# Moving a block's diagonals and output from GpSimd to VectorE in a graph attention kernel

## The diff under test

The diagonals are made by VectorE in four products behind slot (3, 5), and a block's output too: empty rows behind (0, 4), reciprocal and squares of the undivided sums behind (0, 5), their reduction behind (0, 6), two products with the reciprocal behind (1, 0) and (1, 1), and the four output pieces behind (3, 1), with the reciprocal folded into the gain. GpSimd keeps the loads and the root. The first load waits for five chunks of x instead of three.

```diff
-    SAVE_AT, TANH_AT = (2, 3), 41
+    SAVE_AT, TANH_AT = (2, 3), 39
...
-            pool.wait_ge(x_in[2], 16)
+            pool.wait_ge(x_in[4], 16)
             load(0, 12)
             pool.wait_ge(mx_ok, 1)
             G.partition_all_reduce(mxg[:, 0:3], mx[:, 0:3], P, RMAX).then_inc(mxg_ok, 1)
-            load(12, 8)
-            diagonals(0)
-            load(20, 4)
+            load(12, 12)
             for b in range(NB):
 
                 item = (b + 1) * NQ * R
-                if b > 0:
-                    empties(b)
-                load(item + 8, 2)
-                if b > 0:
-                    weighted(b)
-                load(item + 10, 4)
+                load(item + 8, 6)
                 if b > 0:
                     root(b)
-                load(item + 14, 4)
-                if b > 0:
-                    finish(b)
-                load(item + 18, 4)
-                if b + 1 < NB:
-                    diagonals(b + 1)
-                load(item + 22, 2)
+                load(item + 14, 10)
...
                 if pair == 0:
                     act.wait_ge(first_ok, b + 1)
-                    act.wait_ge(vb_ok, b + 1)
+                    if b > 0:
+                        act.wait_ge(ob_ok, b)
...
+                if stage == 3:
+
+                    if b > 1:
+                        dve.wait_ge(masked, d_upto((b - 1) * ST))
+                        dve.wait_ge(summed, a_upto((b - 1) * ST))
+                    after(links[0])
+                    for r in range(R):
+                        c = b % 2 * BLK + r * P
+                        last = V.tensor_scalar(diag[:, c:c + P], identb[:, :], rs[:, 4, r:r + 1], None, ALU.mult)
+                    last.then_inc(diag_ok, 1)
...
+            def fin_empty(done):
+
+                dve.wait_ge(acc_out, 2 * done)
+                for r in range(R):
+                    last = V.scalar_tensor_tensor(acc_sb[:, r, :], musum[:, :], flag[:, (done - 1) % 2, r:r + 1],
+                                                  acc_sb[:, r, :], ALU.mult, ALU.add)
+                counted(last)
+
+            def fin_squares(stage):
+
+                after(links[0])
+                if stage == 0:
+                    V.reciprocal(fs[:, 0, :], acc_sb[:, :, D])
+                    counted(V.tensor_tensor(sq[:, :, :], acc_sb[:, :, 0:D], acc_sb[:, :, 0:D], ALU.mult))
+                if stage == 1:
+                    counted(V.tensor_reduce(fs[:, 11, :], sq[:, :, :], AX_X, ALU.add))
+                if stage == 2:
+                    counted(V.tensor_tensor(fs[:, 11, :], fs[:, 11, :], fs[:, 0, :], ALU.mult))
+                if stage == 3:
+                    counted(V.tensor_tensor(fs[:, 11, :], fs[:, 11, :], fs[:, 0, :], ALU.mult))
...
+            def fin_out(done):
+                dve.wait_ge(gain_ok, done)
+                dve.wait_ge(xb_in, 16 * done)
+                if done > 1:
+                    dve.wait_ge(out_ok, 16 * (done - 1))
+                for r in range(R):
+                    last = V.scalar_tensor_tensor(ob[:, r, :], acc_sb[:, r, 0:D], fs[:, 10, r:r + 1], xb[:, r, :],
+                                                  ALU.mult, ALU.add)
+                    if done == NB and r == 1:
+                        last.then_inc(ob_ok, 1)
+                last.then_inc(ob_ok, 1)
...
-                        if finish and (k, slot) == (0, 5):
-                            fin_den(b)
-                        if finish and (k, slot) == (1, 3):
-                            fin_squares(b)
-                        if finish and (k, slot) in ((1, 4), (1, 5)):
-                            fin_seed(b, slot - 4)
-                        if finish and (k, slot) == (2, 3):
+                        if finish and (k, slot) == (0, 4):
+                            fin_empty(b)
+                        if finish and (k, slot) in ((0, 5), (0, 6), (1, 0), (1, 1)):
+                            fin_squares(((0, 5), (0, 6), (1, 0), (1, 1)).index((k, slot)))
+                        if finish and (k, slot) in ((1, 2), (1, 3)):
+                            fin_seed(b, slot - 2)
+                        if finish and (k, slot) == (2, 2):
                             fin_norm(b)
-                        if finish and (k, slot) == (2, 6):
-                            fin_gain(b)
+                        if finish and (k, slot) in ((2, 5), (2, 6)):
+                            fin_gain(b, slot - 5)
+                        if finish and (k, slot) == (3, 1):
+                            fin_out(b)
...
+                        if b + 1 < NB and (k, slot) == (3, 5):
+                            row_stats(b + 1, 3)
...
-            after(counted(V.reciprocal(fs[:, 0, :], acc_sb[:, :, D])))
-            after(counted(V.tensor_tensor(vb[:, :, :], acc_sb[:, :, 0:D],
-                                          fs[:, 0, :].unsqueeze(2).broadcast_to([P, R, D]), ALU.mult)))
-            after(counted(V.tensor_tensor(sq[:, :, :], vb[:, :, :], vb[:, :, :], ALU.mult)))
-            after(counted(V.tensor_reduce(fs[:, 11, :], sq[:, :, :], AX_X, ALU.add)))
+            counted(last)
+            fin_squares(0)
+            for stage in range(1, 4):
+                fin_squares(stage)
+            after(links[0])
```

More of the change, by code:

```diff
@@ L109, in gat_kernel @@
         acc_sb = sb("acc_sb", [P, R, DV])
-        fm = sb("fm", [P, R, DV])
         con = sb("con", [P, 2, R])
@@ L113, in gat_kernel @@
         ob = sb("ob", [P, R, D])
-        vb = sb("vb", [P, R, D])
         fs = sb("fs", [P, 12, R])
@@ L166, in gat_kernel @@
         flag_ok = sem("flag_ok")
-        d_ok = sem("d_ok")
         bits_ok = sem("bits_ok")
@@ L176, in gat_kernel @@
         acc_out = sem("acc_out")
[L177 to L180, removed]
         seed_ok = sem("seed_ok")
@@ L289, in _ @@
             G.memset(ident[:, :], 0.0).then_inc(pool_c, 1)
-            G.memset(ones[:, :], 1.0).then_inc(vb_ok, 1)
+            G.memset(ones[:, :], 1.0)
             G.memset(half[:, :], 0.5)
@@ L308, in chain @@
                 pool.wait_ge(pool_c, links[0])
[L310 to L315, removed]
             def load(first, n):
@@ L325, in load @@
                                 ).then_inc(adj_in[r], 16)
[L327 to L353, removed]
             def root(done):
@@ L652, in row_stats @@
                     dve.wait_ge(rowmax, maxima[0])
-                    if b > 0:
-                        dve.wait_ge(diag_ok, b)
                     counted(V.tensor_reduce(rs[:, 0, :], pm[:, :, :], AX_X, ALU.max))
@@ L665, in row_stats @@
                     after(links[0])
-                    V.tensor_tensor(rs[:, 4, :], rs[:, 1, :], rs[:, 2, :], ALU.min).then_inc(d_ok, 1)
+                    counted(V.tensor_tensor(rs[:, 4, :], rs[:, 1, :], rs[:, 2, :], ALU.min))
+                if stage == 3:
[7 more added lines that the diff above has]
+                    last.then_inc(diag_ok, 1)
             def step(g):
@@ L674, in step @@
                                        mb[g % BANKS][:, :], ALU.max, ALU.add).then_inc(t_ok, 1)
-            def fin_den(done):
-                dve.wait_ge(acc_ok, done)
-                V.reciprocal(fs[:, 0, :], acc_sb[:, :, D]).then_inc(rden_ok, 1)
             x2, y = fs[:, 2, :], fs[:, 4, :]
-            def fin_squares(done):
-                dve.wait_ge(sq_ok, done)
-                counted(V.tensor_reduce(fs[:, 11, :], sq[:, :, :], AX_X, ALU.add))
+            def fin_empty(done):
[15 more added lines that the diff above has]
+                    counted(V.tensor_tensor(fs[:, 11, :], fs[:, 11, :], fs[:, 0, :], ALU.mult))
             def fin_seed(done, stage):
@@ L698, in fin_norm, with fin_gain @@
                 V.tensor_scalar(fs[:, 8, :], y, 1.0 / EPS, None, ALU.min).then_inc(inv_ok, 1)
[L700 to L705, removed]
+            def fin_gain(done, stage):
+                if stage == 0:
+                    dve.wait_ge(tanh_ok, done)
+                    dve.wait_ge(inv_ok, done)
+                    counted(V.scalar_tensor_tensor(fs[:, 9, :], fs[:, 7, :], MAX_NORM, fs[:, 8, :], ALU.min,
+                                                   ALU.mult))
+                else:
+                    after(links[0])
+                    V.tensor_tensor(fs[:, 10, :], fs[:, 9, :], fs[:, 0, :], ALU.mult).then_inc(gain_ok, 1)
+            def fin_out(done):
[9 more added lines that the diff above has]
+                last.then_inc(ob_ok, 1)
             def dve_block(b):
@@ L746, in _ @@
                     row_max(R * k + r, (junk[:, :], junk_p)[r % 2])
-            for stage in range(3):
+            dve.wait_ge(consts, 1)
+            for stage in range(4):
                 row_stats(0, stage)
@@ L756, in _ @@
             b = NB - 1
-            dve.wait_ge(ob_ok, b)
             for pair in range(2):
@@ L766, in _ @@
                                                   acc[:, c:c + DV], ALU.mult, ALU.add)
-            after(counted(last))
```

(13 more changed lines are left out.)

## The computation

```python
h = jnp.maximum(_layernorm(x, axis=-1), 0.0)
# _L0_gnn_ref(h, adj, a):
x_tan = _logmap0(h)                       # arctanh(|h|) * h / |h|
wh1 = x_tan @ a[:D]
wh2 = x_tan @ a[D:]
e = jax.nn.leaky_relu(wh1 + wh2.T, 0.2)
scores = jnp.where(adj > 0, e, NEG_INF)
attention = jax.nn.softmax(scores, axis=1)
x_tan_prime = attention @ x_tan
out = x + _proj(_expmap0(x_tan_prime))    # tanh(|v|) * v / |v|, its norm held under 0.999
```

## The kernel as it stood

| what | value |
|---|---|
| time, median of 3 runs | 1309.58 us (1309.32 to 1311.13) |
| profiled execution: its own time / its span | 1311.63 / 1309.8 us |
| TensorE busy | 1249.9 us (95%) |
| VectorE busy | 1104.1 us (84%) |
| ScalarE busy | 1101.8 us (84%) |
| GpSimd busy | 582.7 us (44%) |
| 400 to 640 us: TensorE, VectorE, ScalarE, GpSimd busy | 237.0, 212.6, 206.3, 126.0 us |
| 160 to 1200 us: VectorE's D steps wait for TensorE's mask | 92.1 us in 63 waits |
| 160 to 1200 us: ScalarE's exponentials wait for VectorE's D steps | 74.3 us in 128 waits |
| 160 to 1200 us: TensorE's masks wait for ScalarE's scores | 12.3 us in 26 waits |
| 160 to 1200 us: VectorE's masks wait for loads or their issue | 21.3 us in 19 waits |

### Profiler output for the unedited kernel

One profiled execution on the slowest core, in us unless ns is written; L12 is line 12 of the kernel. 1 busy time (PEld: TensorE's weight loads), 2 busy tenths in 40 slices (PEclk: granted clock), 3 DMA queues, 4 the chain that ended last, 5 costly groups with the idle time before them and its releaser, 6 DMA issues.

```text
span 1309.8 us, 32111 instructions
## 1 busy us (share of the span) xinstructions
PE 1249.9 (95%) x12689; PEld 1232.8 (94%) x12689; DVE 1104.1 (84%) x1518; ACT 1101.8 (84%) x1802; POOL 582.7 (44%) x585
## 2 busy tenths in 40 slices
PE   7767999999999999999999999999999999999997
PEld 6667999999999999999999999999999999999996
DVE  7698988988888899888989898888989898888333
ACT  7895888888888888888888888888888888888885
POOL 1102135455465455546455554536445554645110
PEclk9997999999999999999999999999999999999999
DMA  9666564856747574865747475774757485672000
GB/s 232 117 127 130 107 125 79 174 100 133 136 89 147 112 144 91 163 121 108 145 96 153 92 160 97 147 137 90 145 114 149 77 176 102 123 143 52 16 1 26
DMA packets 64919, 153.10 MB, mean 117 GB/s; under 512 B 5312, under 2 KB 29952, under 8 KB 64768
## 3 DMA queue, kind: packets, MB, share of 16 engines
q0 software_dynamic: 36864, 134.23, 54.4%
q1 hardware_dynamic: 27904, 16.81, 4.8%
HBM read 281.02 MB, written 4.23 MB: 218 GB/s over the span
## 4 chain that ended last, share of the span: by engine, by line
PE 55%; POOL 11%; DVE 10%; DMA 10%; issue 9%; ACT 4%; DVEq 0%; SPq 0%; ACTq 0%; POOLq 0%
PE acc L874 44%; PE mb L860 11%; DMA adj_sb<-in_adj_dram 10%; DVE junk L616 4%; POOL fs L362 2%; POOL fs L364 2%; POOL fs L363 2%; DVE t_sb L673 2%; ACT s_sb L408 2%; POOL fs L361 1%; POOL adj_sb L323 1%; DVE s_sb L627 1%; POOL fs L359 1%; ACT mb L421 1%; ACT v L471 1%
## 5 line engine op out<-in xcount | busy, mean ns | idle before, releaser
L874 PE MATMUL acc<-v,p_sb 128*128 128x129 f32 x8192 | 1028.8, 279 | 0.4 <-ACT p_sb L434 0.4
L874 PEld LDWEIGHTS acc<-v,p_sb 128*128 128x128 f32 x8192 | 957.7, 192 | 0.6 <-ACT p_sb L434 0.6
L616 DVE CUSTOM_DVE_ANT_0 junk<-s_sb,brow 128x2048 bf16<-128x2048 bf16 x248 | 576.1, 2323 | 0.0
L673 DVE SCALAR_TENSOR_TENSOR t_sb<-a8row,nb,mb 128x512 f32<-128x512 f32 x448 | 332.1, 741 | 152.3 <-PE mb L860 152.2
L434 ACT ACTIVATE p_sb<-mb,pbias 128x512 f32<-128x512 f32 x576 | 387.1, 678 | 68.0 <-PE acc L874 66.1
L434 ACT ACTIVATE p_sb<-t_sb,bias 128x512 f32<-128x512 f32 x448 | 321.9, 719 | 112.7 <-DVE t_sb L673 91.5
L421 ACT ACTIVATE mb<-a8row,rbias 128x512 f32<-128x512 f32 x576 | 391.8, 680 | 0.0
L860 PE MATMUL mb<-diag,s_sb 128*128 128x128 bf16 x4096 | 318.7, 220 | 24.4 <-ACT mb L421 16.6
L860 PEld LDWEIGHTS mb<-diag,s_sb 128*128 128x128 bf16 x4096 | 273.3, 98 | 36.4 <-ACT mb L421 21.8
L323 POOL DMA_DIRECT2D adj_sb<-in_adj_dram x256 | 150.1, 595 | 177.7 <-DVE s_sb L627 122.7
L627 DVE TENSOR_SCALAR s_sb<-adj_sb 128x4096 bf16<-128x4096 bf16 x120 | 153.1, 1277 | 26.1 <-issue 19.9
(11 more groups left out here) (121 smaller groups left out, 398.0 us busy)
## 6 DMA issues: line engine op xcount, KB each, us to landing
adj_sb<-in_adj_dram POOLq DMA_DIRECT2D x256, 512.0 KB, 7.5
v<-in_x_dram SPq DMA_DIRECT2D x8, 512.0 KB, 7.2
a8row<-a_rows_dram SPq DMA_DIRECT2D x16, 256.0 KB, 7.9
xb<-in_x_dram SPq DMA_DIRECT2D x16, 256.0 KB, 3.6
out_dram<-ob SPq DMA_DIRECT2D x15, 256.0 KB, 2.5
out_dram<-ob SPq DMA_DIRECT2D x2, 128.0 KB, 1.9
avec<-in_att_dram SPq DMA_DIRECT2D x2, 0.5 KB, 3.5
a_rows_dram<-tr_a SPq DMA_DIRECT2D x1, 32.0 KB, 6.9
```

The costliest lines, as they stand in the source:

```text
L616: V.tensor_tensor_reduce(product, mask_at(item // R, r), brow[:, k * QW:(k + 1) * QW], 1.0, -1.0, ALU.mult, ALU.max, pm[:, r, k:k + 1]).th ...
L673: V.scalar_tensor_tensor(t_sb[:, d % 3, :], a8row[:, b % 2 * BLK:b % 2 * BLK + BLK], nb8[:, j:j + 1], mb[g % BANKS][:, :], ALU.max, ALU.ad ...
L874: last = T.matmul(acc[:, c:c + DV], p_sb[:, g % 4, r * P:(r + 1) * P], v[:, j, :], start=(j == 0 and r % 2 == 0), stop=True, skip_group_ch ...
```

## On the chip

Change in run time: +0.85%.

The changed kernel takes 1321.79 us (median of 4 runs, 1321.26 to 1323.09) against 1309.70 us for the kernel before in the same runs: slower by 12 us, ratio 1.0085 (95% interval 1.0072 to 1.0098). It lies inside the forecast range, 8 us above the forecast time. The profiled execution took 1323.09 us, its span is 1321.3 us.

A forecast was written before the change was run, and what follows sets the result against it. The prediction took TensorE to bound the kernel, busy for 237 of 240 us; start +2, loop +3 over 15 blocks and tail about 0 summed to +5 us, 1314 us, range 1303 to 1325.

The forecast's parts named there:

- What bounds the kernel: Loop: TensorE bounds, idle about 0.8 us in a block of 73.3 us; at most some 12 us can be won.
- The start of a block: Loop, ahead of slot (1, 3): VectorE's lag behind TensorE rises from about 0.7 to 3.2 us; +0.7 us a block.
- The end of a block: Loop: VectorE no longer waits 1.26 us for a late load, pays 1.1 us for output pieces; about -0.5 us a block.
- The first load: Kernel start: awaiting five chunks of x, the load goes out near 14.8 us, first entries about 5 us later; +2 us.
- The tail: Kernel end: one product of 0.69 us goes, three small steps of 0.2 us come; about 0.
- The sum: Whole kernel: start +2 us, loop +3 us over 15 blocks, tail about 0; +5 us, 1314 us.
- The rival it named: Loop: buffers cover the block-start lag, only the block-end gain stays, -7 us, start costs nothing; 1303 us; faster given 0.32.

## Looking back

### Why the prediction was right on the whole, and where its steps were not

**Main cause.** The change is slower by 12 us (1321.79 against 1309.70 us) because VectorE's new work at the start of a block makes it late for the steps that follow, and TensorE waits. Slot (k, s) is quarter k of a block and s the D step in it, a step whose scores VectorE makes. The 16 steps from slot (k, 4) to (k + 1, 4) take 18.30 us when nothing holds TensorE. The two quarters from (0, 4) to (2, 4) now take 19.29 and 18.95 us, a loss of 1.65 us a block. The second half of a block gives 0.98 us back (19.02 and 18.88 became 18.30 and 18.62), so a block takes 75.17 us and not 74.50. One run shows each side. With the four additions of 1.14 us moved one slot forward, into a wait of 2.1 us, the changed kernel took 1307.30 us, 14.5 us less, with all its work unchanged. With the input of GpSimd's root (a chain of fourteen small operations) moved two slots forward in the kernel before, and nothing moved to another engine, that kernel took 1295.93 us, 14 us less than before.

**What bounds the kernel.** The prediction said TensorE, with a block of 73.3 us, some 0.8 us idle in it and at most some 12 us to win in the loop. TensorE is right: with the root early, the kernel before ran blocks of 73.41 us, and TensorE was busy for 239.9 of 240 us. The room was larger: a block took 74.50 us and lost 1.3. In the block it read the loss is 1.12 us, which is what TensorE's weight loads waited (0.54 and 0.58 us); it added up the waits of the matmuls behind them (0.37 and 0.41 us). The early root alone gained 14 us.

**The start of a block: mechanism right, size too small.** The prediction counted VectorE's lag at slot (1, 3), expected it to rise from 0.7 to 3.2 us, named 1.46 us as spare and took +0.7 us a block. It measured +1.65. The lag was nearly right: VectorE reaches slot (1, 3) 17.61 us after (0, 4) and not 15.51, 2.1 us later. The spare time was not 1.46 us. That is the wait at slot (1, 4), and in the changed kernel 0.87 us of it are still there while TensorE has already lost time. What counts is slot (1, 3) itself, and (3, 3) in the second half: in every kernel traced here TensorE loses what VectorE needs beyond 15.96 us from (0, 4) or (2, 4) to get there. So the kernel before had 0.45 us to spare. With the additions one slot forward VectorE came 16.55 us after (0, 4) and 0.59 us were lost; with only the reduction ahead of its old place 16.17 us, and 0.21 were lost. The forecast also disagrees with its own figures: it read a lag of 2.2 us as the cause of the idle time of 0.8 us, and took only 0.7 us for a lag of 3.2.

**The end of a block: gain right in sign, too small, and its cause not seen.** The prediction ascribed the 1.26 us that VectorE waits for a late load to GpSimd, without saying to which of its work, set the output pieces that VectorE takes over against them and took -0.5 us a block. It measured -0.98. That output and diagonals left GpSimd is not the reason, as two runs show. With only these two moved to VectorE the wait stayed, 1.33 us on average against 1.43, and the kernel took 1316.87 us, 6 us more than before. With them left on GpSimd and the start of a block on VectorE the second half lost nothing. The cause is the root: four loads stand behind it in GpSimd's queue. In the kernel before it started 3.9 us after step (1, 4) and ended 15.6 us after it; in the changed kernel it started 0.8 us before that step and ended 6.0 us after it. The diff moved the seed from slots (1, 4) and (1, 5) to (1, 2) and (1, 3), and the prediction passed over these lines. Undoing them in the changed kernel, with the small steps that follow the root, cost 10.4 us (1332.18 us). The late load also makes the size: before, VectorE reached slot (3, 3) 17.26 us after (2, 4), and without the wait of 1.43 us that is 15.83, less than 15.96. The output pieces on VectorE, which stand ahead of that slot, are themselves a cost: 0.32 us a block when the root is early (18.62 against 18.30 in the last quarter), and 0.36 when it is late (19.38 against 19.02 in the third).

**The first load.** The prediction took +2 us for waiting for five chunks of x. The loop starts 0.72 us later, and no run shows that the five chunks are the reason: with three awaited again it started 0.2 us earlier, with three awaited and the output back on GpSimd 0.3 us later, each in a single execution. The load left at 13.52 us, not at the estimated 14.8, and ScalarE's first mask began at 20.43 us and not at 19.89; the load, issued 3.6 us later, met an engine that needed the entry only about when it came.

**The tail.** It took the end for unchanged; it is 9.7 us against 10.0.

**The sum.** +2, +3 and 0 made 1314 us; +0.7, +11.1 and -0.3 were measured. The outcome came out on the forecast side because the loss at the start of a block is larger than the gain at its end. The prediction had that balance right and the size of each part wrong: both were about half of what was measured, and as they have opposite signs their errors partly cancelled. That the number came within 8 us is so far luck. The rival it named, a lag that the buffers cover, is what the kernel with the additions one slot earlier comes nearer to: 0.59 us are still lost at the start of a block, and it took 1307.30 us, less than before.

**Why the root takes 11.8 or 6.8 us.** A product of 128 x 4 on GpSimd takes 0.20 us, but 2.22 us when one of VectorE's row maxima (2.28 us) runs beside it, and about 1.2 us beside a mask (1.22 us). In the kernel before five of the root's fourteen operations were stretched so; in the changed kernel two were, as six passed at 0.20 us during VectorE's wait of 0.87 us and the D step behind it. The Trainium skill, "SBUF — State Buffer", section "Who interferes with whom", says that a VectorE instruction with two SBUF inputs contends with a GpSimd instruction that reads SBUF; its section "SBUF: two separate sides" says that the one that starts first has the shared ports for its whole length, while the other blocks fully. The trace agrees: the row maximum has two such inputs, and GpSimd's operation, started 0.1 us after it at 588.47 us, ends at 590.69 us, within 0.1 us of its end:
```profile
588.36 2.28 DVE L616 CUSTOM_DVE_ANT_0 junk<-s_sb,brow 128x2048 bf16<-128x2048 bf16 x1
588.47 2.22 POOL L363 TENSOR_TENSOR fs<-con,fs 128x4 f32<-128x4 f32 x1
```
With the root put back late in the changed kernel the chain took 11.9 us again. So the moment at which a chain starts on GpSimd decides its length too, by 5 us here.

### What to carry to other kernels

Work given to a busy engine costs by its place: put it ahead of a point where the engines are in step, into the wait. The wait at the next such point is not the time to spare in between; here it was 1.46 us and only 0.45 us were free, as the engine that VectorE feeds needs each step in time and not only the last. Compare instead how late the engine comes to a fixed step in several versions, and what each lost. Where one queue issues loads between pieces of arithmetic, read what stands directly ahead of a late load, and when that piece got its input; the big operation further down the queue may have nothing to do with it. In a diff that moves work between engines, the lines that only move a small step by a slot or two deserve a term of their own: here they were worth 14 us.

### What was not expected of the hardware

Operations of 0.20 us on GpSimd stretched to 2.2 us, elevenfold, beside a VectorE operation of 2.28 us, and the same chain of fourteen took 11.8 us or 6.8 us by its start alone. VectorE's own operation, the first to start, was hardly longer for it, 2.28 us either way. The other direction shows too: a VectorE mask of 1.22 us took 1.62 us beside GpSimd's addition of x, which had started first, at 613.91 us of the kernel before.
```profile
611.25 3.20 POOL L374 TENSOR_TENSOR ob<-ob,xb 128x512 f32<-128x512 f32 x1
613.91 1.62 DVE L627 TENSOR_SCALAR s_sb<-adj_sb 128x4096 bf16<-128x4096 bf16 x1
```
